# One chunk fewer in the dense part of a graph network's message sums: DENSE_CHUNKS from 14 to 13

## The chip, the core and the metric

The kernel runs on one core of a Trainium2 chip. The metric is the device time of one execution in microseconds (us). Five engines work side by side: TensorE (PE in the profile, its weight loads PEld), VectorE (DVE), ScalarE (ACT), GpSimd (POOL) and SyncE (SP). Each runs its own list of instructions in order and waits for others on semaphores.

## What is computed

A graph network over 12,500 nodes with 128 features and 200,000 edges, the edges sorted by destination. The nodes are normalised and encoded, then five layers follow, and a decoder whose sigmoid is added to the input:

```python
h = relu(layernorm(x)); h = relu(h @ enc_w1.T + enc_b1) @ enc_w2.T + enc_b2
def step(h, w):                       # five times, w = conv_w[layer]
    m = h @ w
    agg = segment_sum(m[src], dst, num_segments=n_nodes)
    gi = agg @ gru_wih.T + gru_bih;  gh = h @ gru_whh.T + gru_bhh
    r, z = sigmoid(ir + hr), sigmoid(iz + hz)
    n = tanh(i_n + r * h_n)
    return (1.0 - z) * n + z * h      # the node update
out = x + sigmoid(relu(relu(h) @ dec_w1.T + dec_b1) @ dec_w2.T + dec_b2)
```

## The kernel before

**Tiles and chunks.** The nodes are padded to 12,544 and cut into 25 chunks of 512 (the last has 256). A layer must form `agg` for each chunk and then update it. The node features lie in device memory as a table of rows of 256 numbers, a high and a low half of 128 each, whose sum is the feature. `agg` is formed in one of two ways.

**Dense.** For the first chunks of a layer the count matrix (how often node s is a source for node d) is multiplied with the whole table. The count matrix is built once, during layer 0, as bytes, and stored in device memory (`adjacency`). Each chunk is 14 pieces of 7 blocks of 128 sources. Per piece, SP loads 448 KB of counts (`load_piece`, L664), ScalarE widens them to floats in two units (`expand_unit`, L1057), and PE does 14 matmuls of 512 columns, a block's high and low half against its counts (`sum_unit`):

```python
for at in range(a, e):
    block = k.piece(i, p) * PIECE + at
    for half in range(2):
        last = mm(strip_ps, parts[:, block, half, :], counts[:, 0 if k.first else p % 2, at, :],     # L1819
```

When the 14 pieces of a chunk are summed, ScalarE copies the bank out (`strip_done`, L1067). `parts` is the whole table in on-chip memory; SP reloads it in seven portions as a layer's new table comes in.

**Gathered.** For the remaining chunks the edges are taken in tiles of 128, eight tiles a group, eight groups a chunk; a group covers 64 destination nodes or somewhat more. POOL issues an indirect DMA for each tile, which fetches 128 rows of the table (128 KB) into one of four slots, and waits before each group for the slot to be free, that is for the sum of the group four before:

```python
wait(pool, summed, c * STEPS + (k.group + s - SLOTS + 1))
pool.sem_inc(turns[0], 1)
for t in range(tiles_of(c, s)):
    at = s * GT + t
    nc.gpsimd.indirect_dma_start(messages[:, slot, t, :, :]..., None, table[k.layer % 2],            # L885
        bass.IndirectOffsetOnAxis(ap=src_stage[:, at:at + 1], axis=0)).then_inc(gathered[slot], 16)
```

VectorE builds a selection matrix for the group (L1346), PE adds the group's rows with eight matmuls (`sum_group`, L1725), VectorE joins the halves (L1370), PE puts the sums in their columns (`place_group`, L1732), and VectorE adds them to the running chunk (L1393).

**The order.** It is written out by hand in steps, one for each gathered group of a layer. In a step PE does `sum_group`, then the parts of the node updates (`gru_steps`) that are due, then the dense pieces given to this step, then `place_group`. The pieces are spread evenly, `pieces_to(step) = FRONT - (FRONT - n_pieces) * (step + 1) // end`, with FRONT = 12 done or under way at the start and `end` seven steps (LIGHT) before the last; in those seven light steps only up to 6 pieces (AHEAD) of the next layer are done. The 25 node updates are at least three steps apart. So for layers 1 to 4 there are 84 steps (85 groups, with one ahead of the first step), 14 x 14 = 196 pieces, and `end` = 77.

**Layer 0** has 10 dense chunks (FIRST_DENSE) and 116 steps. Beside its own sums it builds the counts of all DENSE_CHUNKS chunks, in sets: VectorE makes one-hot matrices (`one_hots`, L1475 to L1480), PE multiplies them (`build_counts`, L1803, four matmuls a set), ScalarE copies the counts out as 16-bit numbers (`count_edges`, L1037, two copies a set), SP stores them (L650). There are 14 x 32 = 448 sets; 32 of them are built in the first six steps, the others are spread evenly up to step 109. A prologue ahead of layer 0 normalises and encodes the nodes and finds where each dense chunk's edges begin.

**The end of a layer.** The last chunk's update waits for the last group. When its table rows are stored, POOL begins the gathers of the next layer.

Of the kernel before, what the change touches and what calls it, by code (L numbers as in the profile page):

```python
# [13 lines left out]
I32 = mybir.dt.int32  # L14
# [30 lines left out]
WINDOW = GROUP_NODES + 2 * MARGIN  # L45
# [6 lines left out]
TILE_COLS = CHUNKS * ITER_TILES  # L52
GROUP_COLS = CHUNKS * STEPS
SUM_COLS = CHUNK + MARGIN


DENSE_CHUNKS = 14
FIRST_DENSE = 10

PIECE = 7  # L60
# [15 lines left out]
SUB = 4  # L76
SUBS = DENSE_CHUNKS * CHUNK // SUB
SET = 4
# [3 lines left out]
CHUNK_SETS = CHUNK_PAIRS // SET_PAIRS  # L82
ALL_PAIRS = DENSE_CHUNKS * CHUNK_PAIRS
SETS = DENSE_CHUNKS * CHUNK_SETS
EIGHTH = 64
EIGHTHS = CHUNK // EIGHTH
HALF = EIGHTH // 2
EIGHTH_PAIRS = EIGHTH // PAIR_NODES
ALL_EIGHTHS = DENSE_CHUNKS * EIGHTHS
ROW = PIECE * EIGHTH  # L90
# [7 lines left out]
FIRST_COLS = -(-TILE_COLS // P)  # L98
KEY_BANKS = -(-2 * DENSE_CHUNKS * P // CHUNK)

# [9 lines left out]
assert PLACE + WINDOW + ROWS // 2 <= CHUNK  # L110
assert MARGIN <= GROUP_NODES and TILE_NODES * GT == GROUP_NODES and FIRST_DENSE < DENSE_CHUNKS
assert PIECE * PIECES == BLOCKS and PIECES % 2 == 0 and KEYS <= CHUNK and KEYS < 2048
# [171 lines left out]
def gnn(nc, x, src, dst, dst_next, firsts, group_firsts, dst_rows, windows, weights, biases, dec_b2, out):  # L284
# [17 lines left out]
    with ctx:  # L302
# [60 lines left out]
        def carve(elements, dt=F32, size=4):  # L363

            at = taken[0]
            taken[0] += (elements * size + 3) // 4
            assert taken[0] <= ROOM
            piece = room[:, at:taken[0]]
            return piece if dt is F32 else piece.bitcast(dt)
# [25 lines left out]
        tile_diag, tile_equal, tile_before, tile_messages, tile_sums = (carve(P) for _ in range(5))  # L395
        tile_halves = carve(2 * H)
        sum_rows = carve(CHUNK)
        cols_i = carve(WINDOW, I32)
        group_firsts_i = carve(GROUP_COLS, I32)
        group_first = carve(GROUP_COLS)  # L400
        place_i = carve(GROUP_COLS, I32)
        assert taken[0] <= BUILD_ROOM
        taken[0] = BUILD_ROOM
        edge_keys = carve(2 * SUBS)
# [27 lines left out]
        dst_i_room = carve(max(TILE_COLS, SUBS), I32)  # L432
        dst_i = dst_i_room[:, 0:TILE_COLS]
        src_i = carve(TILE_COLS, I32)
        limits = carve(SUBS)
        base_f = limits[:, 0:TILE_COLS]
        before_limit = [carve(SUBS, BF16, 2) for _ in range(2)]
        tile_dsts = carve(SUBS, I32)
        edges = carve(2 * SUBS, I32)
# [1587 lines left out]
```

## Time and profile before

| | us |
|---|---|
| median of three runs (5125.53 to 5131.6) | 5127.29 |
| time of the profiled execution | 5125.53 |
| its span, first to last instruction | 5123.7 |
| PE busy | 4770.6 (93%) |
| ACT busy | 3824.3 (75%) |
| POOL busy | 3523.5 (69%) |
| DVE busy | 2254.3 (44%) |

A share of busy time is a mean over the whole span. The time that an engine spends between two instructions, be it on issuing, is not in it; a view of single instructions shows it. Times in the views are counted from the first instruction.

### The profile page before, as it was taken

What the parts mean: (1) busy time and instruction counts of PE and PEld (TensorE: products, weight loads), DVE (VectorE), ACT (ScalarE), POOL (GpSimd) and SP (SyncE); (2) the same over time, 40 slices, a digit from 0 to 9 for tenths busy, and PEclk for the clock granted to TensorE, in tenths of its full rate; (3) what the DMA queues carried; (4) which work ended last, traced back from release to release, by engine and by line L of the source; (5) the groups of instructions that cost most, each with busy time, mean ns of one, the idle gap of its engine ahead of it and who ended that gap; (6) DMA issues with size and microseconds to landing.
All of it is one profiled execution on the core that took longest, in us unless ns stands there. A gap on an engine that the chain in (4) does not pass through costs nothing.

```text
span 5123.7 us, 64808 instructions
## 1 busy us (share of the span) xinstructions
PE 4770.6 (93%) x21939; PEld 3594.3 (70%) x21939; DVE 2254.3 (44%) x5877; ACT 3824.3 (75%) x3481; POOL 3523.5 (69%) x3677
## 2 busy tenths in 40 slices
PE   4689999999989999998999999899999989999998
PEld 2356666666667777777777777677777767777776
DVE  7677787887623333333333332333333233333234
ACT  3467787777678887776888787688787767877785
POOL 2577776777657776766777766577776757767665
PEclk8799999999999999999999999999999999999999
DMA  6898888898977777787777778777777877766675
GB/s 203 261 277 256 259 259 250 258 266 246 308 221 233 231 236 221 235 287 227 233 234 240 225 230 270 237 229 240 233 228 226 257 257 218 230 202 212 203 217 155
DMA packets 710835, 1218.04 MB, mean 238 GB/s; under 512 B 283969, under 2 KB 440898, under 8 KB 710402
## 3 DMA queue, kind: packets, MB, share of 16 engines
q1 hardware_dynamic: 534688, 733.36, 46.9%
q0 software_dynamic: 175408, 478.91, 30.3%
q8 instruction: 179, 2.93, 0.2%
q10 hardware_dynamic: 434, 1.81, 0.1%
q14 instruction: 126, 1.03, 0.1%
HBM read 1018.25 MB, written 195.49 MB: 237 GB/s over the span
## 4 chain that ended last, share of the span: by engine, by line
PE 81%; ACT 7%; DMA 5%; DVE 4%; issue 2%; SPq 0%; POOL 0%; DVEq 0%; ACTq 0%; POOLq 0%
PE four_ps L1819 53%; PE agg_ps L1725 7%; ACT counts L1057 4%; PE four_ps L1803 4%; PE agg_ps L1732 3%; DMA raw<-adjacency 2%; PE r_ps L1741 2%; DMA h_old<-states 2%; PE z_ps L1741 2%; PE r_ps L1747 2%; PE z_ps L1747 2%; PE four_ps L1748 2%; PE r_ps L1754 2%; ACT room L1037 1%; ACT strip_sum L1067 1%
## 5 line engine op out<-in xcount | busy, mean ns | idle before, releaser
L885 POOL DMA_INDIRECT messages<-table,src_stage x3631 | 3487.7, 961 | 1510.7 <-issue 1129.0
L1057 ACT ACTIVATE counts<-raw 128x2048 fp32r<-128x2048 uint8 (+1 forms) x1848 | 3027.0, 1692 | 623.3 <-PE four_ps L1819 446.1
L1819 PE MATMUL four_ps<-counts,parts 128*128 128x512 f32 x12936 | 3212.1, 403 | 124.4 <-ACT strip_sum L1067 62.0
L1819 PEld LDWEIGHTS four_ps<-counts,parts 128*128 128x128 f32 x12936 | 2431.9, 190 | 739.5 <-issue 147.8
L1346 DVE TENSOR_TENSOR selection<-agg_ps,dst_stage 128x1024 fp32r<-128x1024 bf16 (+1 forms) x457 | 555.6, 1216 | 2198.4 <-PE agg_ps L1732 2197.7
L1725 PE MATMUL agg_ps<-messages,selection 128*128 128x256 f32 x3631 | 572.1, 300 | 20.1 <-DMA messages<-table,src_stage 20.1
L1725 PEld LDWEIGHTS agg_ps<-messages,selection 128*128 128x128 f32 x3631 | 489.9, 191 | 21.3 <-DMA messages<-table,src_stage 21.0
L1037 ACT ACTIVATE room<-four_ps 128x392 uint16<-128x392 f32 x896 | 389.9, 497 | 150.8 <-PE four_ps L1803 120.4
L1803 PE MATMUL four_ps<-w,h_old 128*128 128x392 bf16 x896 | 208.2, 341 | 43.9 <-ACT room L1037 30.8
L1732 PE MATMUL agg_ps<-place,rows 128*128 128x192 f32 x914 | 227.5, 330 | 20.1 <-DVE rows L1370 20.1
L1370 DVE TENSOR_REDUCE rows<-agg_ps 128x128 f32<-128x256 f32 x457 | 189.8, 415 | 118.2 <-PE agg_ps L1725 118.2
L1803 PE MATMUL four_ps<-room 128*128 128x392 bf16 x896 | 208.9, 342 | 34.2 <-ACT room L1037 18.6
L1732 PEld LDWEIGHTS agg_ps<-place,rows 128*128 128x128 f32 x914 | 172.6, 192 | 67.5 <-DVE rows L1370 21.9
L1803 PEld LDWEIGHTS four_ps<-w,h_old 128*128 128x128 bf16 x896 | 66.8, 99 | 153.3 <-ACT room L1037 67.4
L1006 ACT ACTIVATE gate_n<-gate_r,b 128x512 f32<-128x512 f32 (+1 forms) x125 | 88.9, 711 | 112.6 <-DVE gate_r L1428 112.4
L1803 PEld LDWEIGHTS four_ps<-room 128*128 128x128 bf16 x896 | 67.7, 100 | 142.3 <-ACT room L1037 55.2
L997 ACT ACTIVATE gate_r<-r_ps,b_rz 128x512 f32<-128x512 f32 (+1 forms) x125 | 84.3, 675 | 108.0 <-PE r_ps L1747 70.4
L1368 DVE TENSOR_SCALAR place<-numbers,place_cols 128x192 f32<-128x192 bf16 x457 | 147.2, 322 | 0.0
L1259 DVE TENSOR_TENSOR table_stage<-four_ps,table_stage 128x512 fp32r<-128x512 f32 (+1 forms) x75 | 51.0, 680 | 195.0 <-ACT table_stage L1012 195.0
L1067 ACT ACTIVATE strip_sum<-four_ps 128x512 f32<-128x512 f32 x66 | 71.0, 1075 | 79.9 <-PE four_ps L1819 79.9
L1393 DVE TENSOR_TENSOR running<-running,agg_ps 128x128 f32<-128x128 f32 x393 | 109.1, 278 | 14.9 <-PE agg_ps L1732 14.9
L1741 PE MATMUL r_ps<-h_old,w 128*128 128x512 f32 (+1 forms) x200 | 104.4, 604 | 10.2 <-DMA h_old<-states 10.2
(203 smaller groups left out, 3171.0 us busy)
## 6 DMA issues: line engine op xcount, KB each, us to landing
raw<-adjacency SPq DMA_DIRECT2D x924, 448.0 KB
adjacency<-room SPq DMA_DIRECT2D x112, 784.0 KB
parts<-table SPq DMA_DIRECT2D x35, 1792.0 KB, 13.1
messages<-table,src_stage POOLq DMA_INDIRECT x3631
table<-table_stage SPq DMA_DIRECT2D x108, 512.0 KB, 3.1
h_old<-states SPq DMA_DIRECT2D x120, 256.0 KB, 5.3
states<-h_new SPq DMA_DIRECT2D x108, 256.0 KB, 4.8
table<-room SPq DMA_DIRECT2D x12, 512.0 KB, 3.0
```

The lines of the kernel that those rows point to most:

```text
L885: nc.gpsimd.indirect_dma_start(messages[:, slot, t, :, :].rearrange("p i f -> p (i f)").bitcast(F32), None, table[k.layer % 2], bass.Indir ...
L1037: nc.scalar.activation(eighth_counts[:, eighth % 2, :, j * SUB:(j + 1) * SUB], count_banks[q % COUNT_BANKS][:, 0:KEYS].rearrange("p (k d) ...
L1057: nc.scalar.activation(to, raw[:, p % 2, :, a * EIGHTH:e * EIGHTH].rearrange("p q (k d) -> p k q d", d=EIGHTH), ACT.Copy).then_inc(expande ...
L1346: ops.tensor_tensor(selection[:, s % 2, 0:n, :], on_each(cols_ps[s % 2].bitcast(BF16), n), along(dst_stage[:, at:at + n], ROWS), ALU.is_eq ...
L1368: ops.tensor_scalar(place[:, :], numbers[:, :], place_cols[:, bass.ds(c * STEPS + s, 1)], None, ALU.is_equal)
L1370: ops.tensor_reduce(rows[:, :], agg_ps[s % 2][:, 0:2 * H].rearrange("p (i f) -> p f i", i=2), AX_X, ALU.add).then_inc(combined, 1)
L1725: last = mm(agg_ps[s % 2][:, 0:2 * H], selection[:, s % 2, t, :], messages[:, slot, t, :, :].rearrange("p i f -> p (i f)"), start=(t == 0) ...
L1732: mm(placed_ps[s % 2], rows[:, :], place[:, :], start=True, stop=True, skip_group_check=True).then_inc(placed, 1)
L1741: mm(bank[:, 0:n], wblock(W_HH + gate), h[:, 0:n], start=True, stop=False)
L1747: mm(bank[:, 0:n], wblock(W_FOLD + gate), a[:, 0:n], start=False, stop=True).then_inc(gates_ps, 1)
L1803: last = mm(count_banks[q % COUNT_BANKS][:, 0:KEYS], low_hot[m % HOTS][:, t, :], key_hot[m % HOTS][:, t, :], start=(t % 2 == 0), stop=(t % ...
L1819: last = mm(strip_ps, parts[:, block, half, :], counts[:, 0 if k.first else p % 2, at, :], start=(p == 0 and at == 0 and half == 0), stop= ...
```

## The change

The dense part of layers 1 to 4 has 13 chunks and not 14, and so has the building of counts in layer 0. The 14th chunk (number 13) is gathered in those layers: their steps go from 84 to 92, their groups from 85 to 93, their tiles from 675 to 739, their pieces from 196 to 182 and `end` from 77 to 85. Layer 0 keeps 10 dense chunks and 116 steps; its sets go from 448 to 416. The tables that the prologue alone uses, all carved from one reserved area, are laid out anew: four small ones move to another place in it, and `base_f`, which shared the room of `limits`, gets its own.

```diff
-DENSE_CHUNKS = 14
+DENSE_CHUNKS = 13
 FIRST_DENSE = 10
...
         sum_rows = carve(CHUNK)
-        cols_i = carve(WINDOW, I32)
-        group_firsts_i = carve(GROUP_COLS, I32)
-        group_first = carve(GROUP_COLS)
-        place_i = carve(GROUP_COLS, I32)
         assert taken[0] <= BUILD_ROOM
...
         src_i = carve(TILE_COLS, I32)
+        cols_i = carve(WINDOW, I32)
+        group_firsts_i = carve(GROUP_COLS, I32)
+        group_first = carve(GROUP_COLS)
+        place_i = carve(GROUP_COLS, I32)
+        base_f = carve(TILE_COLS)
         limits = carve(SUBS)
-        base_f = limits[:, 0:TILE_COLS]
```

## Rows read from the trace of the kernel before

**Rows 1.** The page: busy us by engine; the chain that ended last, by line.
```profile
PE 4770.6 (93%) x21939; PEld 3594.3 (70%) x21939; DVE 2254.3 (44%) x5877; ACT 3824.3 (75%) x3481; POOL 3523.5 (69%) x3677
...
PE four_ps L1819 53%; PE agg_ps L1725 7%; ACT counts L1057 4%; PE four_ps L1803 4%; PE agg_ps L1732 3%; DMA raw<-adjacency 2%; PE r_ps L1741 2%; DMA h_old<-states 2%; PE z_ps L1741 2%; PE r_ps L1747 2%; PE z_ps L1747 2%; PE four_ps L1748 2%; PE r_ps L1754 2%; ACT room L1037 1%; ACT strip_sum L1067 1%
```

**Rows 2.** By layer: PE, PEld, DVE, ACT, POOL busy us; PEclk, DMA share, GB/s.
```profile
162.07:1436.75 1274.68, 1132.48 (x5403) 752.77 (x5404) 970.80 (x3057) 919.04 (x1304) 905.18 (x931) 0.96 0.88 263
1436.75:2347.06 910.31, 881.56 (x3988) 695.64 (x3988) 287.75 (x630) 708.30 (x507) 645.75 (x676) 0.99 0.77 239
2347.06:3260.48 913.42, 882.96 (x3988) 696.37 (x3988) 287.92 (x630) 708.12 (x507) 645.06 (x675) 0.99 0.77 239
3260.48:4176.68 916.20, 883.04 (x3988) 696.83 (x3988) 288.03 (x630) 708.17 (x507) 644.95 (x675) 0.99 0.77 238
4176.68:5123.70 947.02, 900.37 (x4048) 701.13 (x4047) 299.15 (x648) 709.66 (x542) 646.78 (x675) 0.98 0.68 208
```

**Rows 3.** Gathers issued in layer 0, 162 to 530.5, and in layer 1, 1436.7 to 1852.5.
```profile
L885 POOL DMA_INDIRECT messages<-table,src_stage x288 | 279.3, 970 | 154.5 <-issue 153.0 <-PE agg_ps L1725 1.2 <-DVE src_stage L1362 0.3
...
L885 POOL DMA_INDIRECT messages<-table,src_stage x328 | 313.7, 956 | 140.7 <-issue 97.2 <-DMA table<-table_stage 41.1 <-PE agg_ps L1725 2.4
```

**Rows 4.** POOL's instructions in order of time: start us, us, instruction, idle before.
```profile
162.07 0.95 POOL L885 DMA_INDIRECT messages<-table,src_stage  x1 [67.06 <-issue]
...
530.58 0.94 POOL L885 DMA_INDIRECT messages<-table,src_stage  x1 [1.81 <-PE agg_ps L1725]
...
1394.72 0.95 POOL L885 DMA_INDIRECT messages<-table,src_stage  x1 [0.30 <-issue]
1436.75 0.94 POOL L885 DMA_INDIRECT messages<-table,src_stage  x1 [41.08 <-DMA table<-table_stage]
...
1852.59 0.94 POOL L885 DMA_INDIRECT messages<-table,src_stage  x1 [2.54 <-PE agg_ps L1725]
...
2320.51 0.95 POOL L885 DMA_INDIRECT messages<-table,src_stage  x1 [0.30 <-issue]
2347.06 0.94 POOL L885 DMA_INDIRECT messages<-table,src_stage  x1 [25.60 <-DMA table<-table_stage]
...
5092.48 0.94 POOL L885 DMA_INDIRECT messages<-table,src_stage  x1 [0.30 <-issue]
```

**Rows 5.** PE's instructions in order of time: first matmuls of five groups.
```profile
173.96 2.08 PE L1725 MATMUL agg_ps<-messages,selection 128*128 128x256 f32 x8 [12.47 <-DMA messages<-table,src_stage]
...
1536.85 1.25 PE L1725 MATMUL agg_ps<-messages,selection 128*128 128x256 f32 x8
...
2273.36 1.25 PE L1725 MATMUL agg_ps<-messages,selection 128*128 128x256 f32 x8
...
2332.92 0.65 PE L1725 MATMUL agg_ps<-messages,selection 128*128 128x256 f32 x3
...
5099.50 0.66 PE L1725 MATMUL agg_ps<-messages,selection 128*128 128x256 f32 x3
```

**Rows 6.** The chain that ended last, in order of time, near the end of layer 1.
```profile
2308.28 0.33 PE agg_ps L1732 x2
2308.60 0.95 PE agg_ps L1725 x8
2309.55 0.86 PE r_ps L1754 x2
2310.41 3.20 PE four_ps L1819 x14
```

**Rows 7.** Groups by line in layer 0, 400 to 1300: busy us, mean ns.
```profile
L1037 ACT ACTIVATE room<-four_ps 128x392 uint16<-128x392 f32 x672 | 291.3, 497 | 57.1 <-PE four_ps L1803 55.2 <-DMA adjacency<-room 0.9
...
L1803 PE MATMUL four_ps<-room 128*128 128x392 bf16 x672 | 152.2, 332 | 18.0 <-ACT room L1037 15.1
...
L1475 DVE TENSOR_SCALAR w<-w,room 128x392 bf16<-128x392 f16 x170 | 57.5, 338 | 31.1 <-PE four_ps L1803 30.8
```

**Rows 8.** The same by-stage view, between the last gather of layer 0 and layer 1.
```profile
1420.00:1440.00 20.00, 12.81 (x32) 9.01 (x33) 6.86 (x16) 8.78 (x9) 2.64 (x3) 0.59 0.49 158
```

## Prediction

> **What bounds the kernel now.** I read the page's busy shares and its chain first [rows 1]. TensorE (PE) is busy for 93% of the span, and one line of it alone, the dense sum of L1819, holds 53% of the chain that ended last. GpSimd (POOL), which issues the gathers, is busy for 69%. Taken alone, these shares say that the change, which takes dense matmuls away and adds gathers, relieves the bound engine and loads an idle one. So the question is how idle POOL really is, and the share doesn't answer it: the time between two gathers is not counted as busy.
>
> The second view is the table by stage, cut at the first gather of each layer [rows 2]. Layer 0 takes 1274.7 us, layers 1 to 3 take 910.3, 913.4 and 916.2, the last one 947.0. In layers 1 to 3 PE is busy for about 882 of some 913 us and POOL for 645.
>
> The third view counts the gathers in a stretch in which POOL never waits for anybody, and the fourth gives their times. In layer 1, 328 gathers are issued [rows 3] between the start at 1436.75 and the one at 1852.59, which is the first to wait for PE noticeably, 2.54 us where 0.30 is the usual gap [rows 4]. That is 1852.59 - 2.24 - 1436.75 = 413.6 us, or 1.261 us for each gather, of which only 0.956 is counted as busy. A group of 8 gathers costs POOL 10.09 us whatever PE does. Layer 1 has 85 groups, 84 of 8 tiles and a last one of 3, so 675 gathers. They start within 2320.51 - 1436.75 = 883.8 us, and at POOL's own pace they would need 674 x 1.261 = 849.9. POOL's true slack is 34 us in a layer of 910, 4% and not 31%.
>
> PE's pace comes from the first matmul of group 8 (1536.85) and of group 76 (2273.36) of layer 1 [rows 5]: 736.5 us for 68 steps, 10.83 us a step. This is slower than POOL's 10.09, so POOL, four slots ahead at most, fills its slots by group 41 and is then held back. PE is the bound today, with a rival 7% behind it.
>
> **What the change takes away and adds in layers 1 to 4.** The dense part goes from 14 chunks to 13 and the gathered part begins one chunk earlier. A dense chunk is 14 pieces of 14 matmuls; a piece costs 3.20 us of PE. A gathered chunk is 8 groups, each 0.95 us of sums and 0.33 us of placing [rows 6]. So PE gives up 14 x 3.20 = 44.8 us a layer and gets 8 x 1.28 = 10.2: 34.6 us less. POOL gets 8 x 10.09 = 80.7 us more. The sizes are lopsided because a gather is cheap for PE and dear for its issuer.
>
> The steps of a layer go from 84 to 92, and the pieces of a step from (196 - 12) / 77 = 2.39 to (182 - 12) / 85 = 2.00. PE's step loses 0.39 x 3.20 = 1.25 us. The 25 node updates are spread over 92 steps and not 84; each has six matmuls of 512 columns, which the trace records as two passes and 0.86 us together [rows 6], so some 5.2 us plus transposes, and thinning them takes off 0.14. PE's step becomes 10.83 - 1.25 - 0.14 = 9.44 us. In the last layer the stage is 947.0 - 916.2 = 31 us longer than the third, 0.37 us a step; its step becomes about 9.8. Both lie under 10.09. **POOL becomes the bound of all four layers**, and from there PE's saving is worth nothing.
>
> **The sum for these layers.** From first to last gather start there will be 92 x 8 + 3 - 1 = 738 intervals of 1.261 us, 930.6 us, in each layer. Behind the last gather comes the tail. Before, the last group's first matmul of layer 1 starts at 2332.92, 12.4 us after the last gather was issued at 2320.51, because PE is still working off its backlog. The next layer starts at 2347.06, 14.1 us later. Where PE waits for a gather, it starts much sooner: the first group of layer 0 is gathered from 162.07, its eighth gather is issued 7 x (0.95 + 0.30) us later, near 170.8, and PE starts at 173.96 after an idle of 12.47 us that ended with the landing [rows 4, 5], 3.1 us. So the tail becomes 3.1 + 14.1 = 17.2 us and the period of layers 1 to 3 is 930.6 + 17.2 = 947.8 us. Against 910.3, 913.4 and 916.2 that is +37.5, +34.4 and +31.6. In the last layer the tail is 5092.48 to 5099.50 to 5123.7, 7.0 + 24.2; it becomes 3.1 + 24.2, so its stage is 957.9 against 947.0, +10.9. Together **+114.4 us**.
>
> **Layer 0.** It keeps its 10 dense chunks, but builds the counts that later layers read, for one chunk less: 416 sets and not 448. In the stretch 400 to 1300 a set costs PE four matmuls, of which half carry the names of this row (672 of them in 152.2 us, 0.226 each), so 0.9 us of PE with overlaps counted; ScalarE two copies of 0.497, 1.0 us; VectorE four comparisons of 0.338 and one wider one, at least 1.4 us [rows 7]. For 32 sets that is 29, 32 and 43 us. PE sets the pace here too: the last gather is issued at 1394.72, 1232.7 us after the first, while POOL's own pace in this layer, 288 gathers [rows 3] from 162.07 to 530.58 less 1.5 us of waiting, is 1.274 us, which makes 930 x 1.274 = 1185. The layer can gain 48 us at most before POOL stops it, and 0 if the time goes to waits between engines instead. I take 26, nearest to PE's own 29, since the step is PE's. The six first steps build one whole chunk as before and gain nothing.
>
> **The prologue and the moved tiles.** The prologue lasts 162 us. Only its per-chunk work shrinks, by a fourteenth, so it gains between 0 and 11.6 us; as most of it is the normalisation of all nodes, I take 2. Giving four small tables and base_f room of their own changes no instruction, no wait and no queue, since they are carved pieces of one reserved area; they cost 0. One adjacency chunk less is stored, in ScalarE's and SP's shadow, and 14 loads of 448 KB in each later layer give way to 64 gathers; the DMA share is 0.77 in the middle layers [rows 2], and SP's queue has fewer entries, so I add 0.
>
> **The clock.** With PE waiting for gathers, does its clock hold? In the steady part it has 9.4 us of work in 10.1, 93%; the whole layer 1 has 882 of 910 at a granted clock of 0.99 [rows 2]. It is different in the last seven steps of a layer, which carry few or no pieces. There PE will work about half of each step, and 1420 to 1440 shows 12.81 us busy in 20 at 0.59, close to the lower level of 1.2 GHz [rows 8]. Those steps have 10.1 us each and take 5.3 at full rate (0.95 + 0.33 + 0.86 + 3.20), 10.7 at half: PE could come out of them a few us late, at most 6 us a layer, 24 in all. I take 0, since PE speeds up again once it is loaded. The Trainium skill, "TensorE: Matmul & The Clock Gate", section "HAM oscillation — how this bites in real kernels", says that gaps in which TensorE waits for data bring the clock down again and again. By that rule the light steps would cost those 24 us; the trace agrees at the layer boundary (0.59) and shows little of it in a whole layer (0.99).
>
> **The issue time of a gather.** It is 0.956 us in layer 1 where VectorE is busy 32% of the time, and 0.970 in layer 0 where it is busy 76% [rows 2, 3]. The Trainium skill, "SBUF — State Buffer", section "SBUF: two separate sides", warns of the "DVE blocks DMA" trap, in which VectorE holds up GpSimd's writing of descriptors. By that rule the added gathers would go at layer 0's pace; by the trace, VectorE's load per step in layers 1 to 4 doesn't rise, so they keep 1.261.
>
> Sum: 5123.7 + 114.4 - 26 - 2 = 5210.1 us of span. The profiled execution's time is 1.8 us above its span and the median another 1.8 above that, so 5213.7 us; I say 5214.
>
> **Rivals.** (a) PE stays the bound, and the change pays. Then each of the four layers falls by 34.6 us, layer 0 by 29: 5127.3 - 138.4 - 29 - 2 = 4958 us. This is the reading of the busy shares. It decides only if 738 gathers fit in a layer of 910.3 - 34.6 - 17.2 = 858.5 us, that is below 1.163 us each, and a gather's 0.95 and its gap of 0.30 make 1.25 at the least (1.261 on average). Even a tie with the time before needs about 1.23. Against it: everything in rows 3 and 4. Chance 0.03, and 0.02 for ending within 0.2% of before. (b) POOL's pace slips to that of layer 0, 1.274, since more gathers and the same traffic meet; 4 x 738 x 0.013 = +38, or the clock costs its 24, or PE in the last layer, whose slowest steps are well above its mean, holds up POOL now and then: 5235 to 5290, point 5250. For it: the same gather was slower where DMA share was 0.88. Against: the share in layers 1 to 3 is 0.77. Chance 0.17. (c) POOL at its bare 1.251 without hiccups and layer 0 at its floor: 5214 - 4 x 738 x 0.011 - 22 = 5160; chance 0.06 for the stretch 5155 to 5190. (d) The change moves POOL to the bound, but layer 0 gains nothing: 5240; this lies inside the range and belongs to the forecast. Chance of the forecast, POOL-bound within 5190 to 5240: 0.72.
>
> **Numbers.** The range runs from 5182 to 5262: it leaves out most of (a), half of (c) and the far end of (b), under 2 in 10, and holds layer 0's two bounds. A measurement of this kernel can tell 0.2%, some 10 us; three runs spread over 6. Faster 0.03, same 0.02, slower 0.95.
>
> **What the profile after would show.** Gathers at 1.26 us each from start to end of layers 1 to 4, with POOL's waits for PE (34 us a layer today) nearly gone; 3887 gathers and not 3631; PE idle before the sums of L1725 until messages land, some 0.6 us a step, 50 us a layer; L1819 with 12152 matmuls and not 12936; the lag of the last group near 3 us; periods near 948, 948, 948 and 958; layer 0 near 1250. POOL's pace above 1.27 would speak for (b), a layer that got shorter for (a). I am wrong if gathers can be issued faster than any stretch here shows, or if POOL, as the bound, is held up by somebody that is hidden today, such as the staging of its indices behind VectorE's work.

## The result, and the profile after

The changed kernel takes 5217.57 us (median of four runs, 5216.2 to 5221.04); four runs of the kernel before have a median of 5129.44. The ratio is 1.0175, 95% interval 1.0161 to 1.019: **slower by 1.75%**, 88 us, where 5214 was forecast. The span of the profiled execution goes from 5123.7 to 5215.6 us, +91.9.

The page of the kernel after answers [rows 1]. The first line is busy time, the others are the chain that ended last, by engine and by line:

```profile
PE 4702.7 (90%) x21332; PEld 3526.3 (68%) x21332; DVE 2294.8 (44%) x5897; ACT 3622.8 (69%) x3301; POOL 3776.4 (72%) x3931
...
POOL 47%; PE 24%; issue 17%; DMA 5%; ACT 4%; DVE 3%; POOLq 0%; DVEq 0%; SPq 0%; ACTq 0%
POOL messages L885 47%; PE four_ps L1819 11%; PE four_ps L1803 3%; PE agg_ps L1725 3%; ACT counts L1057 2%; DMA messages<-table,src_stage 2%; ACT room L1037 1%; DMA h_old<-states 1%; DMA adjacency<-room 1%; PE agg_ps L1732 1%; PE r_ps L1764 0%; DVE gate_r L1247 0%; PE z_ps L1764 0%; PE r_ps L1769 0%; PE z_ps L1769 0%
```

The busy shares hardly move, PE from 93% to 90% and POOL from 69% to 72%, and still name PE. The chain has changed hands: L1819 had 53% of it and has 11%, and the gathers of L885 have 47%, with most of the 17% "issue" being the gap of 0.30 us between two of them. In the middle of layer 1 this is purer still. The same view, for 1500 to 2300 alone, its line of shares:

```profile
by line: POOL messages L885 67.2%; issue 22.2%; PE four_ps L1819 3.4%; DMA messages<-table,src_stage 3.4%; PE agg_ps L1725 1.6%; PE r_ps L1741 0.3%; PE r_ps L1747 0.3%; PE z_ps L1741 0.3%; POOLq L159 0.3%; PE z_ps L1747 0.3%; PE four_ps L17
```

Stage by stage, with the columns of [rows 2]:

```profile
core 0: us, PE busy (x) PEld busy (x) DVE busy (x) ACT busy (x) POOL busy (x), PEclk, DMA share, GB/s
161.44:1404.41 1242.97, 1107.46 (x5275) 745.62 (x5276) 927.02 (x2897) 892.68 (x1238) 917.10 (x931) 0.95 0.88 264
1404.41:2353.76 949.35, 874.83 (x3872) 680.53 (x3872) 307.83 (x675) 663.83 (x478) 705.60 (x740) 0.97 0.74 232
2353.76:3305.93 952.17, 875.10 (x3872) 683.88 (x3872) 308.88 (x675) 663.98 (x478) 706.35 (x739) 0.96 0.75 231
3305.93:4257.64 951.71, 873.64 (x3872) 682.38 (x3872) 309.75 (x675) 663.92 (x478) 705.86 (x739) 0.96 0.75 231
4257.64:5215.60 957.96, 882.18 (x3932) 683.42 (x3931) 320.30 (x693) 667.25 (x513) 707.72 (x739) 0.96 0.68 207
```

Against [rows 2]: prologue -0.6, layer 0 -31.7, layers 1 to 4 +39.0, +38.8, +35.5 and +10.9, which is the +91.9 of the span.

POOL's instructions at the two ends of layer 1, which answer to [rows 4]:

```profile
1404.41 0.94 POOL L885 DMA_INDIRECT messages<-table,src_stage  x1 [42.48 <-DMA table<-table_stage]
...
2333.89 0.95 POOL L885 DMA_INDIRECT messages<-table,src_stage  x1 [0.30 <-issue]
2353.76 0.94 POOL L885 DMA_INDIRECT messages<-table,src_stage  x1 [18.92 <-DMA table<-table_stage]
```

929.5 us for 738 intervals is 1.2595 us each, the pace that POOL had before while it ran free. Its waits over the whole span (in total, times, longest) show that within a layer nobody holds it up any more:

```profile
POOL messages L885 <- issue: 1169.0, 3837, 0.4
POOL messages L885 <- DMA table<-table_stage: 103.4, 4, 42.5
POOL messages L885 <- DVE src_stage L1362: 68.3, 3, 67.7
...
POOL messages L885 <- PE agg_ps L1725: 13.1, 43, 0.3
```

The long waits left are those at the four changes of layer (for the new table) and the one ahead of the first gather. The longest wait for PE is 0.3 us, no more than the gap between any two gathers. The same line of the kernel before:

```profile
POOL messages L885 <- PE agg_ps L1725: 256.2, 143, 11.1
```

The other side of it is in PE's waits in layer 1, where the first of these lines is new:

```profile
PE agg_ps L1725 <- DMA messages<-table,src_stage: 57.5, 30, 3.9
PE four_ps L1819 <- ACT counts L1057: 9.3, 2, 6.7
PE four_ps L1819 <- ACT strip_sum L1067: 2.8, 1, 2.8
```

### The profile page after: what moved, and what is told of

It reads as the page before. It is cut to its first block, busy times and chain, and to the rows that moved or that the text cites. A ratio compares the mean times of both kernels' runs of the same rounds, so it can differ in the third digit from the quotient of the medians.

```text
span 5215.6 us, 63622 instructions
## 1 busy us (share of the span) xinstructions
PE 4702.7 (90%) x21332; PEld 3526.3 (68%) x21332; DVE 2294.8 (44%) x5897; ACT 3622.8 (69%) x3301; POOL 3776.4 (72%) x3931
## 3 DMA queue, kind: packets, MB, share of 16 engines
q14 instruction: 124, 1.02, 0.1%
## 4 chain that ended last, share of the span: by engine, by line
POOL 47%; PE 24%; issue 17%; DMA 5%; ACT 4%; DVE 3%; POOLq 0%; DVEq 0%; SPq 0%; ACTq 0%
POOL messages L885 47%; PE four_ps L1819 11%; PE four_ps L1803 3%; PE agg_ps L1725 3%; ACT counts L1057 2%; DMA messages<-table,src_stage 2%; ACT room L1037 1%; DMA h_old<-states 1%; DMA adjacency<-room 1%; PE agg_ps L1732 1%; PE r_ps L1764 0%; DVE gate_r L1247 0%; PE z_ps L1764 0%; PE r_ps L1769 0%; PE z_ps L1769 0%
## 5 line engine op out<-in xcount | busy, mean ns | idle before, releaser
L885 POOL DMA_INDIRECT messages<-table,src_stage x3887 | 3742.6, 963 | 1353.8 <-issue 1169.0
L1057 ACT ACTIVATE counts<-raw 128x2048 fp32r<-128x2048 uint8 x1736 | 2840.9, 1691 | 592.4 <-PE four_ps L1819 428.6
L1819 PE MATMUL four_ps<-counts,parts 128*128 128x512 f32 x12152 | 3043.1, 405 | 83.9 <-ACT counts L1057 47.8
L1819 PEld LDWEIGHTS four_ps<-counts,parts 128*128 128x128 f32 x12152 | 2294.2, 191 | 660.1 <-issue 162.4
L1346 DVE TENSOR_TENSOR selection<-agg_ps,dst_stage 128x1024 fp32r<-128x1024 bf16 (+1 forms) x489 | 594.6, 1216 | 2220.3 <-PE agg_ps L1732 2219.4
L1725 PE MATMUL agg_ps<-messages,selection 128*128 128x256 f32 x3887 | 629.3, 307 | 250.3 <-DMA messages<-table,src_stage 249.6
L1725 PEld LDWEIGHTS agg_ps<-messages,selection 128*128 128x128 f32 x3887 | 534.6, 198 | 290.5 <-DMA messages<-table,src_stage 289.6
L1037 ACT ACTIVATE room<-four_ps 128x392 uint16<-128x392 f32 x832 | 363.5, 496 | 145.9 <-PE four_ps L1803 120.1
L1741 PE MATMUL z_ps<-h_old,w 128*128 128x512 f32 (+1 forms) x200 | 113.6, 653 | 0.0
L1012 ACT ACTIVATE table_stage<-four_ps 128x512 fp32r<-128x512 f32 (+1 forms) x75 | 43.6, 581 | 92.6 <-PE four_ps L1670 90.0
```

Source lines behind the costliest of these rows:

```text
L885: nc.gpsimd.indirect_dma_start(messages[:, slot, t, :, :].rearrange("p i f -> p (i f)").bitcast(F32), None, table[k.layer % 2], bass.Indir ...
L1037: nc.scalar.activation(eighth_counts[:, eighth % 2, :, j * SUB:(j + 1) * SUB], count_banks[q % COUNT_BANKS][:, 0:KEYS].rearrange("p (k d) ...
L1057: nc.scalar.activation(to, raw[:, p % 2, :, a * EIGHTH:e * EIGHTH].rearrange("p q (k d) -> p k q d", d=EIGHTH), ACT.Copy).then_inc(expande ...
L1346: ops.tensor_tensor(selection[:, s % 2, 0:n, :], on_each(cols_ps[s % 2].bitcast(BF16), n), along(dst_stage[:, at:at + n], ROWS), ALU.is_eq ...
L1725: last = mm(agg_ps[s % 2][:, 0:2 * H], selection[:, s % 2, t, :], messages[:, slot, t, :, :].rearrange("p i f -> p (i f)"), start=(t == 0) ...
L1741: mm(bank[:, 0:n], wblock(W_HH + gate), h[:, 0:n], start=True, stop=False)
```

## The experiments

All ran beside the kernel before on their chip; each ratio is to that, with its 95% interval.

**More work for PE, in both kernels.** If PE sets the pace before and POOL after, the same matmuls should cost time in one kernel alone.

```diff
-                for t in range(n_tiles):
+                for t in [0] * (0 if k.first else 3) + list(range(n_tiles)):
                     last = mm(agg_ps[s % 2][:, 0:2 * H], selection[:, s % 2, t, :], ...
```

> The kernel before, with the first sum matmul of each gathered group of layers 1 to 4 issued three times more (it starts the accumulation, so the result stays the same). Eight of these take 0.95 us of PE in a row, so three add 0.36 us to a step. Theory (PE sets the pace with 14 dense chunks): 4 layers x 77 to 84 steps x 0.36 = +110 to +120 us over the kernel before, 5240 to 5250. Rival (both engines already share the bound, POOL's slack is the one that counts): clearly less, under +60.

> The kernel after, with the same three matmuls added to each group of layers 1 to 4. Theory (POOL sets the pace with 13 dense chunks, PE has 0.6 us a step to spare in layers 1 to 3 and 0.3 in the last): 0 to +12 us over the kernel after, 5217 to 5230. Rival (PE, idle now and then, still sets the end): +110 to +130 as in the kernel before.

Measured: in the kernel before 5222.94 us, 1.019 (1.0173 to 1.0207), +97. In the kernel after 5228.49 us, 1.0202 (1.0185 to 1.0219), which is +11 over the kernel after. Layer 1 of each, busy time by engine:

```profile
1437.60:2375.20 937.60, 911.55 (x4243) 726.09 (x4243) 287.91 (x630) 708.12 (x507) 645.16 (x675) 0.99 0.75 232
```

```profile
1409.50:2361.70 952.20, 897.53 (x4151) 711.92 (x4150) 307.92 (x674) 664.33 (x478) 706.69 (x740) 0.97 0.75 231
```

With 14 chunks layer 1 grows by 27.3 us, about 77 steps of 0.36. With 13 it grows by 2.9, though PE is busy 23 us longer; PE only waits less for messages (36.8 us and not 57.5). The +97 is 13 to 23 under what was expected: by their stages the layers grow by 27.3, 26.2, 21.2 and 20.0, and in the last two PE's waits are 6.6 and 5.1 us shorter than before the edit, which is about what is missing there. Of the +11 of the other kernel 4.7 us lie in layer 0, which the edit doesn't touch. The theory holds for both kernels.

**Half the gathers, in both kernels.** This takes POOL off the bound and shows PE's own pace. In layers 1 to 4 odd tiles are not fetched (the semaphore counts follow), and their slots keep old rows:

```diff
-                    for t in range(tiles_of(c, s)):
+                    for t in range(0, tiles_of(c, s), 1 if k.first else 2):
```

> The kernel after, leaving out every second gather of layers 1 to 4 (odd tiles of a slot keep the rows of layer 0; all matmuls stay). Theory: POOL stops being the bound and PE's own pace shows; layers 1 to 3 fall from 951 to 910 - 35 = 876 us, the last one from 958 to 912, together -270 us, about 4945. Rival (what was lost is PE's own: clock, waits at the steps, the tail): it stays above 5130. A second rival (the gathers' landing and not their issue): half the traffic would also bring this down, but then POOL would show waits for DMA.

> The kernel before, leaving out every second gather of layers 1 to 4 as in the other kernel. Theory (PE-bound with 14 dense chunks): almost nothing, 0 to -15 us, 5114 to 5129, since PE never waited for a gather. With half_after below it by 140 to 180 us, this is the gain that the busy shares promise, paid out only when POOL is taken off. Rival (POOL or its traffic already costs time before): -40 us or more.

Measured: after with half the gathers 4873.19 us, 0.951 (0.9495 to 0.9526); before with half 5099.42 us, 0.9955 (0.9939 to 0.9972). The kernel before gains 27 us, the one after 344. Both leave half of the messages of layers 1 to 4 out of the sums. Layer 1 of half_before, then of half_after:

```profile
1437.60:2343.90 906.30, 879.70 (x3988) 694.40 (x3988) 285.89 (x630) 707.03 (x507) 328.88 (x339) 0.99 0.63 192
```

```profile
1409.40:2267.70 858.30, 841.62 (x3872) 667.27 (x3872) 303.41 (x675) 662.69 (x478) 359.21 (x370) 0.99 0.65 200
```

POOL's waits for PE in half_after, over the whole span:

```profile
POOL messages L890 <- PE agg_ps L1730: 1133.9, 281, 10.8
```

POOL is held up by PE now, and not by a transfer; the traffic fell as well (DMA share 0.65 and not 0.74), which this run can't tell apart from the issuing, but more_dma_after below adds traffic alone and costs 6 us. So with POOL off the bound the change is worth 226 us, the direction of the busy shares and more than the 140 to 180 expected, but it needs half of the gathers gone to come true. The value for PE is larger than either theory had it: 48.0 us in layer 1, not 34.6. PE's busy time falls by 38.1, and its waits by the rest. The direction of every expectation held, the sizes were too small by 74 us after and 12 before.

**Layer 0's part alone.** Layers 1 to 4 keep 14 dense chunks, but only the counts of 13 are built; the 14th chunk is summed with the counts of the 13th.

```diff
+BUILT = 13
-ALL_PAIRS = DENSE_CHUNKS * CHUNK_PAIRS
-SETS = DENSE_CHUNKS * CHUNK_SETS
+ALL_PAIRS = BUILT * CHUNK_PAIRS
+SETS = BUILT * CHUNK_SETS
...
-adjacency[i, :, k.piece(i, p), :]
+adjacency[min(i, BUILT - 1), :, k.piece(i, p), :]
```

> The kernel before with only layer 0's part of the change: the counts of 13 chunks are built and stored (416 sets and not 448), while layers 1 to 4 still sum 14 dense chunks, the 14th of them with the counts of the 13th, so its sums are not the reference's. Theory: the change's gain in layer 0 stands by itself, -26 to -32 us, about 5098; layers 1 to 4 keep 910 to 916 and 947. Rival (layer 0's gain needs the rest of the change): no difference.

Measured: 5099.74 us, 0.9946 (0.9931 to 0.9961), -29. Layer 0 and layer 1:

```profile
164.10:1412.50 1248.40, 1104.15 (x5275) 743.86 (x5276) 926.72 (x2897) 892.13 (x1238) 907.97 (x931) 0.96 0.88 263
1412.50:2324.90 912.40, 883.01 (x3988) 696.65 (x3988) 287.63 (x630) 708.02 (x507) 645.58 (x675) 0.99 0.77 239
```

Layer 0 falls from 1274.7 to 1248.4, and layer 1 stays within 2.1 us. So layer 0's gain doesn't need the rest of the change: -29 for the counts, and by difference some +117 for layers 1 to 4, where the traces of before and after differ by 124.2.

**The moved tables undone.** The kernel before with nothing but `DENSE_CHUNKS = 13`.

> The kernel after without its other part: DENSE_CHUNKS is 13, but the small tables and base_f lie where they lay before. Theory: the moved tables cost nothing, so 5217 +- 5 like the kernel after. Rival (an overlap or a conflict in the moved tables costs or saves time in the prologue): more than 5 us away, all of it before the first gather.

Measured: 5218.79 us, 1.0184 (1.0168 to 1.02), within 1.3 us of the kernel after. The moved tables cost nothing that these runs can tell.

**Two banks for the dense sums, in both kernels.** PE idles where a chunk's sum is copied out before the next may start. In layers 1 to 3 the decoder's bank is free:

```diff
+        def strip_bank(k, i):
+            return dec_ps if 0 < k.layer < LAYERS - 1 and i % 2 == 1 else strip_ps
...
-                    wait(pe, strip_out, i + k.strips)
+                    wait(pe, strip_out, i + k.strips - (1 if strip_bank(k, i) is not strip_bank(*before_strip(k, i)) else 0))
...
-                        last = mm(strip_ps, parts[:, block, half, :], ...
+                        last = mm(strip_bank(k, i), parts[:, block, half, :], ...
```

`before_strip` names the chunk summed before, and ScalarE's copy (L1067) reads the same bank.

> The kernel before, with the dense sums of layers 1 to 3 in two accumulator banks in turn (odd chunks in the decoder's bank, idle in these layers), so that PE starts the next chunk while ScalarE copies the last one out. Theory (PE sets the pace with 14 dense chunks and idles 1.1 us at each of some 14 copies a layer, POOL has 34 us a layer to spare): -10 to -15 us in each of three layers, -30 to -45 in all, 5082 to 5097, better than both kernels. Rival (ScalarE's copy then delays the next piece's widening by as much): 0.

> The kernel after, with the two accumulator banks that made the kernel before 37 us faster. Theory (POOL is the bound, PE's saved idle time is worth nothing): no change, 5217 +- 5. Rival (some of the 90 us lost is still PE's): -20 to -40 us.

Measured: on the kernel before 5089.2 us in five rounds, 0.9923 (0.991 to 0.9937), the fastest of all that leave nothing out and 128 us under the kernel after. On the kernel after 5219.83, 1.019 (1.0173 to 1.0207), no change. Layers 1 to 4 of the faster one:

```profile
1439.70:2340.10 900.40, 878.99 (x3988) 695.63 (x3988) 288.73 (x630) 707.83 (x507) 643.82 (x676) 0.99 0.77 242
2340.10:3238.70 898.60, 877.02 (x3988) 694.38 (x3988) 288.91 (x630) 707.54 (x507) 643.74 (x676) 0.99 0.78 242
3238.70:4139.10 900.40, 881.09 (x3988) 696.87 (x3988) 288.26 (x630) 707.51 (x507) 645.40 (x676) 0.99 0.78 242
4139.10:5089.40 950.30, 902.36 (x4048) 702.08 (x4046) 300.50 (x647) 710.21 (x542) 646.06 (x675) 0.98 0.68 207
```

In layers 1 to 3 PE's busy time is that of [rows 2] within 6 us and the stages are 10 to 16 us shorter: mostly idle time taken out. PE's waits for the copy (L1067), 9.1 us in layer 1 before, are gone from its list. The last layer, which the edit leaves alone, is not shorter. One edit, 39 us or nothing, by which engine is the bound.

**What slows a gather in layer 0.** Its pace there was 1.274 over the first 288 [rows 3, 4] and is 1.290 over the whole of layer 0 in the kernel after, against 1.26 later. One kernel adds VectorE work to layers 1 to 4 (each comparison waits for the one before), one adds traffic:

```diff
+                for _ in range(0 if k.first else 16):
+                    ops.tensor_scalar(ones_all[:, :].bitcast(BF16)[:, 0:WINDOW], numbers[:, :], place_cols[...], None, ALU.is_equal).then_inc(more, 1)
```

```diff
+                    sp.dma_start(sink[k.layer - 1, i, p, :, :], adjacency[i, :, k.piece(i, p), 0:4 * ROW]).then_inc(sunk, 16)
```

> The kernel after, with 16 more small 16-bit comparisons of VectorE on idle memory in each step of layers 1 to 4, some 4 us of a 10.1 us step, so that VectorE is nearly as busy as in layer 0. The gathers' own pace there is 1.260 us, in layer 0 1.290. If VectorE's work is what makes a gather slower in layer 0, the pace goes to 1.275 to 1.29 in layers 1 to 4, and the time up by 45 to 90 us, as POOL is the bound; if it is the DMA traffic of layer 0, the pace stays at 1.260 and the time at 5217 (+10 at most from longer tails).

> The kernel after, with one more copy of 224 KB within device memory behind each load of counts in layers 1 to 4, so that the DMA share of 0.74 there comes near layer 0's 0.88 or above. VectorE's load did not slow the gathers. If traffic does, their own pace goes from 1.260 to 1.27 to 1.29 us and, POOL being the bound, the time up by 30 to 90 us; if neither does, the pace stays within 0.003 of 1.260 and the time within 10 us of the kernel after, unless PE comes to wait for counts that load late.

Measured: with more VectorE work 5304.75 us, 1.0344 (1.0328 to 1.036). The stage rows of its layers 1 and 4, and its first and last gather of layer 1:

```profile
1409.10:2369.40 960.30, 875.30 (x3872) 684.68 (x3871) 720.67 (x2163) 660.54 (x478) 706.52 (x739) 0.96 0.74 229
4293.40:5307.30 1013.90, 894.09 (x3932) 690.21 (x3931) 729.33 (x2181) 664.04 (x513) 707.39 (x739) 0.95 0.64 196
```

```profile
1409.07 0.94 POOL L887 DMA_INDIRECT messages<-table,src_stage  x1 [43.25 <-DMA table<-table_stage]
...
2339.50 0.94 POOL L887 DMA_INDIRECT messages<-table,src_stage  x1 [0.30 <-issue]
2369.45 0.94 POOL L887 DMA_INDIRECT messages<-table,src_stage  x1 [29.01 <-DMA table<-table_stage]
```

VectorE is busy for 75% of layer 1, and the pace is (2339.50 - 1409.07) / 738 = 1.2607 us: unchanged. The 87 us lie elsewhere. The tail behind the last gather of layer 1 grows from 19.9 to 30.0 us, and the last layer, where VectorE and ScalarE also carry the decoder, takes 1013.9 and not 958.0; there POOL waits 43.3 us for PE. The total lay in the band expected for slower gathers, and for another reason; only the pace tells. With more traffic: 5224.02 us, 1.0196 (1.0179 to 1.0213), +6. The DMA share of layer 1 goes from 0.74 to 0.84 and the pace to (2334.55 - 1402.04) / 738 = 1.2636 us, by these rows:

```profile
1402.04 0.95 POOL L893 DMA_INDIRECT messages<-table,src_stage  x1 [33.48 <-DMA table<-table_stage]
...
2334.55 0.95 POOL L893 DMA_INDIRECT messages<-table,src_stage  x1 [0.30 <-issue]
```

0.004 us where layer 0 shows 0.014 to 0.03. Neither settles it. The comparisons added are shorter than those of layer 0 (128x192 of bf16 and not 128x392 of f16), and layer 0 also stores counts in small packets, which no run imitated, so its pace stays open.

## Why the prediction was right

**The total.** The sum gave 5210.1 us of span, and 5215.6 were measured. Its terms missed by more than it did: layers 1 to 4 came out 9.8 us longer than forecast, layer 0 5.7 shorter, the prologue 1.4 longer. That the sum is nearer than its largest miss is luck.

**The bound and its slack.** Right. POOL at 1.26 us a gather, 34 us of slack a layer, was read before the change from the stretch in which it ran free; after the change it runs so through layers 1 to 4, from the first gather of each to the last. pe_extra and banks show PE as the bound on one side only.

**Layers 1 to 4.** +114.4 forecast, +124.2 measured (37.5, 34.4, 31.6, 10.9 against 39.0, 38.8, 35.5, 10.9). The gathers were right to 1 us: 930.6 forecast, 929.5 to 931.6 in the four layers. What missed is the tail behind the last gather, 17.2 us forecast in layers 1 to 3 and 19.9, 21.9 and 21.9 measured. The term in it that failed is "3.1 us from the last gather to PE's start", taken from the first group of layer 0, where PE had nothing else to do. In layer 2 it is 7.8 us (POOL's gathers, then PE):

```profile
3283.99 0.95 POOL L885 DMA_INDIRECT messages<-table,src_stage  x1 [0.30 <-issue]
3305.93 0.95 POOL L885 DMA_INDIRECT messages<-table,src_stage  x1 [21.00 <-DMA table<-table_stage]
...
3275.03 2.08 PE L1725 MATMUL agg_ps<-messages,selection 128*128 128x256 f32 x8 [6.58 <-DMA messages<-table,src_stage]
...
3286.48 1.25 PE L1725 MATMUL agg_ps<-messages,selection 128*128 128x256 f32 x8
...
3291.81 0.65 PE L1725 MATMUL agg_ps<-messages,selection 128*128 128x256 f32 x3
```

The last sum did not wait for its messages: PE was still at the two steps before it. The last group has three gathers, 3.8 us of POOL, but PE's last step takes 5.3 us (3286.48 to 3291.81) and the one before it, with the parts of a node update, took 11.5. The prediction had worked out such a step itself, 5.3 us, under the clock, and left it out of the tail. In layer 3 the sum starts 5.9 us after the last gather, again without a wait, and what follows it takes 16.1 us and not 14.1. In layer 1 it is 6.3 us:

```profile
2339.11 0.49 PE L1732 MATMUL agg_ps<-place,rows 128*128 128x192 f32 x2
2340.17 0.62 PE L1725 MATMUL agg_ps<-messages,selection 128*128 128x256 f32 x3 [0.57 <-DMA messages<-table,src_stage]
```

Here PE waited 0.57 us for the transfer issued at 2333.89, but it had been busy until 2339.60, 5.7 us after that issue. In the last layer the light steps carry no pieces of a next one, PE is done early, and the stretch is 3.2 us, as forecast:

```profile
5189.23 0.95 POOL L885 DMA_INDIRECT messages<-table,src_stage  x1 [0.30 <-issue]
...
5192.39 0.62 PE L1725 MATMUL agg_ps<-messages,selection 128*128 128x256 f32 x3 [0.78 <-DMA messages<-table,src_stage]
```

**PE's saving.** The step that costed it at 34.6 us a layer was too low. Half the gathers bring out 48.0 us in layer 1, of which 38.1 are work and some 10 are waits that the sum left out. It did not count, since the saving is hidden behind POOL, but rival (a) was underpriced: by these runs it would have given some 4900 (5127 less 226, an estimate) and not 4958 us. Its condition, a gather below 1.163 us, was not met, and half_after shows that with it met the gain is there.

**Layer 0.** -26 forecast, -31.7 in this trace and -26.3 in built13. Layer 0 spans 1241 to 1249 us over the eight traces that build 13 chunks of counts, so the forecast was at the edge of that. PE's list is still the chain there, as the prediction had it. The chain of the kernel after between 161 and 1404, its line of shares, and then PE's waits for ScalarE's copies of the counts in layer 0, before and after:

```profile
by line: PE four_ps L1819 28.7%; PE four_ps L1803 14.6%; ACT counts L1057 9.5%; PE agg_ps L1725 5.6%; issue 5.1%; ACT room L1037 4.8%; DMA h_old<-states 4.3%; DMA adjacency<-room 4.1%; POOL messages L885 2.3%; PE r_ps L1764 2.0%; PE agg_ps 
...
PE four_ps L1803 <- ACT room L1037: 49.4, 39, 4.4
...
PE four_ps L1803 <- ACT room L1037: 38.4, 31, 5.8
```

PE's busy time falls by 25.0 us (1132.48 to 1107.46) and these waits by 11.0, while some others grow. POOL's own bound lay nearer than I put it: in this trace it waits 3.0 us for PE, yet gathers from 161.44 to 1360.99, 1.290 us each. So the gathers of the layer could end 33 us sooner at most, not 48; the 1.274 of its first 288 doesn't hold for the rest. In the other seven traces POOL waits 2 to 25 us for PE there. The two are nearly level.

**The prologue and the tables.** -2 forecast, -0.6 measured; the tables 0, and layout_old is within 1.3 us.

**The clock.** I took 0 and kept up to 24 us as a bound. The granted clock of layers 1 to 4 falls from 0.99 to 0.97 and 0.96, and in the last steps of layer 1 it is lower still:

```profile
2290.00:2340.00 50.00, 42.43 (x164) 30.39 (x164) 17.21 (x41) 21.41 (x19) 34.17 (x36) 0.90 0.67 213
```

Where PE catches up and waits again this costs nothing. At the end of a layer it does cost something, since there the last sum waits for PE's own steps. PE's matmuls from the sum at 3275.03 to 3280.51, behind a wait of 6.58 us, and the same work in the kernel before, which had not waited:

```profile
3275.03:3280.51 5.48, 5.48 (x16) 3.92 (x17) 1.12 (x2) 0.60 (x1) 4.06 (x5) 0.56 0.36 102
...
2318.39:2321.63 3.24, 3.24 (x18) 2.29 (x18) 2.87 (x8) 1.61 (x2) 2.46 (x3) 1.00 0.84 211
```

At 0.56, near the lower level of 1.2 GHz, they take 2.2 us longer; in layers 1 and 3 it is 1.7 (at 0.65) and 1.4 (at 0.66). Together these are some 5 of the 9.8 us by which layers 1 to 4 were missed, an estimate that takes each of them to reach the end of its layer in full. The term taken as 0 was mis-sized by that much, and its bound of 24 held. The rule of the Trainium skill, "TensorE: Matmul & The Clock Gate", section "HAM oscillation — how this bites in real kernels", that a PE made to wait for data is slowed down now and then, is borne out by the clock.

**VectorE and the gathers.** The trap of the Trainium skill, "SBUF — State Buffer", section "SBUF: two separate sides", in which VectorE holds up GpSimd's writing of descriptors, did not show with the comparisons added in more_dve_after: at 75% of VectorE the pace is 1.2607 us. Whether the wider comparisons of layer 0 slow its gathers, no run here shows.

## What to carry to other kernels

Moving work from a busy engine to an idle-looking one pays only up to the second engine's true pace. Read that from a stretch in which it waits for nobody, start to start with the gap included, and count how many such intervals the new plan needs: here 31% of apparent idleness were 4%. The price of a unit differs by engine, 35 to 48 us for PE against 81 for the issuer of gathers, so a coarse step overshoots the balance even where a fine one would pay; and idle time of the bound engine, such as a wait for an accumulator to be copied out, is the better place to look.

## What the runs showed of the hardware

A gather of 128 rows of 1 KB costs the issuing engine 0.95 us and a gap of 0.30 in layers 1 to 4, and neither a VectorE at 75% nor 18% more bytes a second (232 to 273 GB/s) changes the mean pace of layer 1 by more than some 0.004 us. The time from the issue to the start of the sum that waited for it varied: 3.1 us at the first group of layer 0, 3.2 at the last one of the last layer and 6.3 at the last one of layer 1. A PE that had waited 6.58 us for messages ran its next 5.5 us at a granted clock of 0.56.
